# Packing the experts' last rows, two half tiles of two experts at a time

**Profile.** The page is one execution under the profiler, slowest core; times in us unless marked ns, Lnnn a source line. Parts: engine busy times, 40 slices in busy tenths (PEclk is TensorE's granted clock), DMA queues, the critical chain, the costliest instruction groups (busy, mean ns, idle before and its releaser), DMA issues.

```text
span 445.7 us, 13467 instructions
## 1 busy us (share of the span) xinstructions
PE 391.8 (88%) x4814; PEld 327.5 (73%) x4814; DVE 247.8 (56%) x922; ACT 215.4 (48%) x488; POOL 180.9 (41%) x266
## 2 busy tenths in 40 slices
PE   8669999999999999999998999966599999999800
PEld 7547778777777777877766888865489999999600
DVE  1335666777677777777787456721333333333345
ACT  1434466555655566655654465521355555555200
POOL 1111225354534544354443457631545555554300
PEclk9998999999999999999999999999999999999955
DMA  7973455434745466353531212111122222222189
GB/s 232 261 178 108 102 151 191 137 94 143 180 134 143 108 171 175 124 154 98 180 114 40 54 49 73 38 40 36 48 64 72 70 73 73 73 71 73 36 267 311
DMA packets 49501, 52.76 MB, mean 118 GB/s; under 512 B 16800, under 2 KB 36576, under 8 KB 49440
## 3 DMA queue, kind: packets, MB, share of 16 engines
q1 hardware_dynamic: 42512, 39.78, 31.3%
q0 software_dynamic: 4768, 10.28, 7.5%
q10 hardware_dynamic: 2176, 2.10, 1.5%
HBM read 42.65 MB, written 9.76 MB: 118 GB/s over the span
## 4 chain that ended last, share of the span: by engine, by line
PE 71%; DMA 13%; issue 5%; DVE 4%; ACT 2%; POOL 1%; SPq 1%; ACTq 1%; DVEq 0%; POOLq 0%
PE xa L1390 14%; PE sa L1209 6%; PE turn L1178 6%; PE sa L1441 5%; PE gp L1441 5%; DMA ctx_in<-in_ctx 5%; PE turn L1417 4%; PE xa L1282 4%; PE sa L1153 3%; PE xa L1209 3%; PE xa L1294 3%; PE sa L1251 3%; PE sa L1356 3%; DMA w<-choice_rows 2%; PE xa L1153 2%
## 5 line engine op out<-in xcount | busy, mean ns | idle before, releaser
L1390 PE MATMUL xa<-ctxT,ctx_in 128*128 128x128 f32 x624 | 79.1, 279 | 1.3 <-ACT ctxT L758 1.2
L1390 PEld LDWEIGHTS xa<-ctxT,ctx_in 128*128 128x128 f32 x624 | 77.4, 195 | 3.6 <-issue 1.6
L608 POOL DMA_INDIRECT choice_rows<-exp_scaled,ids x39 | 38.2, 980 | 60.8 <-DVE exp_scaled L1102 58.6
L645 ACT COPY ctxT<-turn 128x512 f32<-128x512 f32 x64 | 37.3, 589 | 23.6 <-PE turn L1178 23.6
L597 POOL DMA_INDIRECT ctxT<-normed_rows,ids x39 | 37.9, 972 | 24.6 <-DMA ids<-slots 14.1
L752 ACT COPY ctx_in<-w 128x1024 f32 x39 | 40.6, 1045 | 10.7 <-issue 7.3
L524 POOL TENSOR_TENSOR var_eps<-mean_var,eps 128x1 f32<-128x1 f32 x48 | 9.8, 204 | 87.6 <-DVE mean_var L787 85.7
L1087 DVE TENSOR_TENSOR ctxT<-xa,b_cols 128x512 f32<-128x512 f32 x39 | 26.9, 691 | 32.8 <-PE xa L1390 26.0
L1178 PE MATMUL turn<-cst,ctx_in 128*128 128x128 f32 x256 | 39.1, 278 | 4.2 <-DMA ctx_in<-in_ctx 3.3
L758 ACT COPY ctxT<-turn 128x256 f32<-128x256 f32 x39 | 14.5, 372 | 49.5 <-PE turn L1153 44.7
L568 POOL DMA_INDIRECT slots<-slot_row,place_slot x32 | 32.1, 1005 | 11.3 <-issue 10.3
(11 more groups left out here) (165 smaller groups left out, 816.8 us busy)
## 6 DMA issues: line engine op xcount, KB each, us to landing
ctx_in<-in_ctx SPq DMA_DIRECT2D x16, 1024.0 KB, 6.5
w<-in_W SPq DMA_DIRECT2D x16, 512.0 KB, 5.1
x_in<-in_x SPq DMA_DIRECT2D x16, 128.0 KB
ctx_last<-in_ctx SPq DMA_DIRECT2D x16, 128.0 KB
normed_rows<-xn SPq DMA_DIRECT2D x16, 128.0 KB, 2.1
w<-choice_rows ACTq DMA_DIRECT2D x8, 256.0 KB, 7.9
w<-choice_rows SPq DMA_DIRECT2D x8, 256.0 KB, 7.1
out<-x SPq DMA_DIRECT2D x8, 256.0 KB, 6.3
```

What stands on the lines that cost most here:

```text
L608: nc.gpsimd.indirect_dma_start(out=choice_rows, out_offset=bass.IndirectOffsetOnAxis(ap=ids[:, t.slot, 2:3], axis=0), in_=exp_scaled[:, t. ...
L645: nc.scalar.copy(ctxT[:, g.p, b, :, 0:S - 1], turn[(b + 1) // 2 % 2][:].rearrange("p (c k) -> p c k", c=DC)).then_inc(s["ctxT_ready"], 1)
L1390: last = mm(xa[t.pair][:, m * P:(m + 1) * P], w1_now[:, t.pair, k, m * P:(m + 1) * P], xgT[:, t.pair, k], start=(k == 0), stop=(k == DC - 1))
```

**Old kernel.**

| what | value |
|---|---|
| median of 3 runs | 446.85 us (441.24 to 447.09) |
| the profiled execution | 447.52 us, its span 445.7 us |
| TensorE busy in the span | 391.8 us (88%) |
| VectorE, ScalarE, GpSimd busy | 247.8, 215.4, 180.9 us |
| 330 to 410 us: TensorE / VectorE / ScalarE busy of each 10 us | 10.0 / 3.7 to 4.4 / 5.2 to 5.8 us |
| granted TensorE clock from 310 to 420 us | 1.00 |
| ReLU of a tile (ScalarE, L735) | 630 ns |
| copy of 128x256 turned rows (ScalarE, L758) | 372 ns |
| copy of 128x512 from PSUM (ScalarE, L645) | 589 ns |
| scaling by the gate (VectorE, L1102) | 353 ns |
| last ReLU, down-projections and scatters | 418.4 to 423.4 us |

**Reference program.**

```python
logits = x_flat @ gate_W                       # 2048 x 8
gates = jax.nn.softmax(logits, axis=-1)
tk_g, tk_i = jax.lax.top_k(gates, TOP_K)       # TOP_K = 2
tk_g = tk_g / (jnp.sum(tk_g, axis=-1, keepdims=True) + 1e-08)
cw = jnp.sum(jax.nn.one_hot(tk_i, E, dtype=x.dtype) * tk_g[..., None], axis=1)
out = x_flat
for e in range(E):                             # E = 8
    h = jax.nn.relu(x_flat @ W1[e] + b1[e])    # W1[e] 256 x 512
    out = out + cw[:, e:e + 1] * (h @ W2[e] + b2[e])   # W2[e] 512 x 256
```

**Modification.** The most full tiles that any routing is sure to have are 25 (FULL): 12 early ones and 13 later ones hold 128 rows of one expert as before. All that is left is cut into pieces of 64 rows, and 11 packed tiles hold two pieces each, which may belong to two experts; 36 tiles in all. In a packed tile the turned rows are the stationary operand (64 columns a piece) and the weights are the moving one: W1 of 512 columns and W2 of 256 columns, for each piece in its own half of the array's columns. The hidden layer comes out with rows on partitions, is copied to SBUF by ScalarE, turned by four more transposes, and then gets its bias from VectorE in two parts. The first piece's weights are read in place; the second piece's W1 is copied by ScalarE and its W2 by VectorE. A second table is made by VectorE at the first late tile. The loops over late tiles are written out. Other lines of the diff share semaphores to make room.

```diff
-TILES = (N * TOP - E) // P + E
+PART = 64
+PARTS = P // PART
+FULL = -(-(N * TOP - E * (P - 1)) // P)
+REST = N * TOP - FULL * P
+PACKED = -(-((REST + E * (PART - 1)) // PART) // PARTS)
+TILES = FULL + PACKED
...
+def parts(which):
+    return [(j, e, slice(j * PART, (j + 1) * PART)) for j, e in enumerate(which)]
...
         @block.scalar
...
+            def packed(t):
+                relu(t)
+                if t.index() + 1 < TILES:
+                    rows_out(tile(t.index() + 1))
+                if t.index() + 2 < TILES:
+                    expert_xT(tile(t.index() + 2))
+                    current_w1(tile(t.index() + 2))
+
+            def rows_out(t):
+
+                if not is_full(t):
+                    act.wait_ge(s["hid_ps"], t.count())
+                    nc.scalar.copy(hid_rows, xa[t.pair][:]).then_inc(s["hid_rows_ready"], 1)
...
         @block.vector
...
+            def part_hidden(t):
+
+                dve.wait_ge(s["hid_turned"], t.count(FULL))
+                for j, e, part in parts(part_experts[t.index()]):
+                    last = nc.vector.tensor_tensor(hid[:, t.pair, :, part].unsqueeze(1), turn[1][:].rearrange("p (c n) -> p c n", c=HID // P)[:, :, part].unsqueeze(1),
+                                                   b1_cols[:, bass.ds(e, 1)].unsqueeze(3).broadcast_to([P, 1, HID // P, PART]), ALU.add)
+                last.then_inc(s["hid_biased"], 1)
+
+            def second_w2(t):
+
+                part_experts[t.index()] = experts_of(t, mybir.EngineType.DVE)
+                nc.vector.tensor_copy(w2_now[:, t.pair].unsqueeze(1), w2[:, bass.ds(part_experts[t.index()][1], 1)]).then_inc(s["w2_ready"], 1)
+
+            def scaled(t):
+                wait(dve, scattered_out[t.pair], t.pair_visits(1) * 16)
+                nc.vector.tensor_scalar(exp_scaled[:, t.pair], exp_out[:, t.pair], ids[:, t.slot, 1:2].bitcast(F32), None, ALU.mult).then_inc(s["exp_scaled_ready"], 1)
+
+            def part_out(t):
+
+                dve.wait_ge(s["exp_ps"], t.count())
+                for j, e, part in parts(part_experts.pop(t.index())):
+                    last = nc.vector.tensor_tensor(exp_out[part, t.pair].unsqueeze(1), down_bank(t)[part, 0:D].unsqueeze(1), b2_rows[part, bass.ds(e, 1)], ALU.add)
+                last.then_inc(s["exp_out_ready"], 1)
+                dve.wait_ge(s["exp_out_ready"], t.count())
+                scaled(t)
...
+            def full(t):
+                if t.index() == EARLY:
+                    part_table()
+                following = tile(t.index() + 1)
+                if is_full(following):
+                    hidden(following)
                 expert_out(t)
+                if t.index() + 2 >= FULL:
+                    second_w2(tile(t.index() + 2))
+
+            def packed(t):
+                part_hidden(t)
+                if t.index() > FULL:
+                    part_out(tile(t.index() - 1))
+                    if t.index() + 1 < TILES:
+                        second_w2(tile(t.index() + 1))
...
         @block.tensor
...
+            def up_parts(t):
+
+                if t.index() == FULL:
+                    pe.wait_ge(w1_in, E * 16)
+                    pe.wait_ge(s["table_ready"], 3)
+                part_expert[t.index()] = first_expert(t)
+                pe.wait_ge(s["w1_ready"], t.count())
+                pe.wait_ge(s["xgT_ready"], t.count())
+                for k in range(DC):
+                    for j, w, part in parts((w1[:, bass.ds(part_expert[t.index()], 1), k], w1_now[:, t.pair, k].unsqueeze(1))):
+                        last = mm(xa[t.pair][part, :].unsqueeze(1), xgT[:, t.pair, k, part], w,
+                                  start=(k == 0), stop=(k == DC - 1), tile_position=(0, j * PART))
+                last.then_inc(s["hid_ps"], 1)
+
+            def turn_hidden(t):
+
+                pe.wait_ge(s["exp_out_ready"], EARLY)
+                if t.index() > FULL:
+                    pe.wait_ge(s["hid_biased"], t.index())
+                pe.wait_ge(s["hid_rows_ready"], t.count(FULL))
+                transposes(turn[1], hid_rows, HID // P).then_inc(s["hid_turned"], 1)
+
+            def down_parts(t):
+
+                pe.wait_ge(s["exp_out_ready"], t.count(2))
+                pe.wait_ge(s["hid_ready"], t.count())
+                pe.wait_ge(s["w2_ready"], t.count(FULL))
+                e = part_expert.pop(t.index())
+                for k in range(HID // P):
+                    for j, w, part in parts((w2[:, bass.ds(e, 1), k], w2_now[:, t.pair, k].unsqueeze(1))):
+                        last = mm(down_bank(t)[part, 0:D].unsqueeze(1), hid_relu[:, t.pair, k, part], w,
+                                  start=(k == 0), stop=(k == HID // P - 1), tile_position=(0, j * PART))
+                last.then_inc(s["exp_ps"], 1)
...
+            def packed(t):
+                turn_hidden(t)
+                if t.index() + 1 < TILES:
+                    up_parts(tile(t.index() + 1))
+                if t.index() + 2 < TILES:
+                    turn_rows(tile(t.index() + 2))
+                if t.index() > FULL:
+                    down_parts(tile(t.index() - 1))
...
-            pe.wait_ge(s["exp_out_ready"], EARLY)
             turn_rows(early(EARLY + 1))
-            tiles(pe, step)
+            tiles(full, packed)
+            down_parts(tile(TILES - 1))
```

More of the change, by code:

```diff
@@ L54 @@
 C_TILE = C_TOKEN + G * TOP * 2
-C_FULL = C_TILE + TABLE
-C_EARLIER = C_FULL + N // P
+C_FULL = C_TILE + SUBS
+C_QUARTER = C_FULL + N // P
+C_PARTS = C_QUARTER + SUBS
+C_EARLIER = C_PARTS + REST // PART
 C_UP_TO = C_EARLIER + P
@@ L129, in ring_visits, with ids_count @@
         return self.i * (LOOK // RING) + (self.c // RING + 1)
-    def slot_visits(self):
-        return self.i + (self.c // LOOK + 1)
+    def ids_count(self):
+        loads = (1 if n < FULL else PARTS for n in range(self.index() % LOOK, self.index() + 1, LOOK))
+        return 16 * sum(loads)
     def pair_visits(self, before=0):
@@ L138, in ahead, with tiles @@
         return Tile(self.i, self.c + n)
[L141 to L150, removed]
+def tiles(full, packed):
+    for n in range(EARLY, FULL):
+        full(tile(n))
+    for n in range(FULL, TILES):
+        packed(tile(n))
 def wait(engine, semaphore, value):
@@ L181, in early, with tile, is_full @@
     return Tile(0, n)
+def tile(n):
+    return Tile(n // LOOK, n % LOOK)
+def is_full(t):
+    return t.index() < FULL
+def parts(which):
+    return [(j, e, slice(j * PART, (j + 1) * PART)) for j, e in enumerate(which)]
 def run(*steps):
@@ L315, in perceiver_layer @@
         row_skip = sb("row_skip", [1, E])
+        taken = sb("taken", [1, E + 1])
+        late_end = sb("late_end", [1, E])
+        late_skip = sb("late_skip", [1, E])
+        rest = sb("rest", [1, E])
+        taken_gain = sb("taken_gain", [1, E])
+        rest_parts = sb("rest_parts", [1, E, REST // PART])
+        part_count = sb("part_count", [1, E])
+        part_end = sb("part_end", [1, E])
+        part_skip = sb("part_skip", [1, E])
+        part_start = sb("part_start", [1, SUBS])
         early_count = sb("early_count", [1, E])
@@ L350, in perceiver_layer, with experts_of @@
         exp_bank = [sa[2], gp]
-        def turn_bank(t):
-            return turn[0] if isinstance(t.i, int) and t.index() < EARLY else turn[t.pair]
         def down_bank(t):
-            return turn[1] if isinstance(t.i, int) and t.index() < EARLY else exp_bank[t.pair]
+            return turn[1] if t.index() < EARLY else exp_bank[t.pair]
+        def experts_of(t, engine):
+            first = FULL + (t.index() - FULL) * PARTS
+            return nc.values_load_multi_w_load_instructions(table[0:1, 0, first:first + PARTS], engines=(engine,), min_val=0, max_val=E - 1)[1]
         consts_in, xw_in, xb_in, sw_in, rows_in = (sem(n) for n in ("consts_in", "xw_in", "xb_in", "sw_in", "rows_in"))
@@ L476, in _, with load_ids, load_part_ids @@
             pipeline(sp, slot)
-            def first_slot(t):
-                return sp.value_load(table[0:1, 1, bass.ds(t.index(), 1)], min_val=0, max_val=SLOTS - P)
-            def load_ids(t, first):
+            def load_ids(t):
+                first = sp.value_load(table[0:1, 1, t.index():t.index() + 1], min_val=0, max_val=SLOTS - P)
                 sp.dma_start(ids[:, t.slot], slots[bass.ds(first, P)]).then_inc(ids_loaded[t.slot], 16)
+            def load_part_ids(t):
+                first = FULL + (t.index() - FULL) * PARTS
+                _, rows = nc.values_load_multi_w_load_instructions(table[0:1, 1, first:first + PARTS], engines=(mybir.EngineType.SP,),
+                                                                   min_val=0, max_val=SLOTS - PART)
+                for j, row, part in parts(rows):
+                    sp.dma_start(ids[part, t.slot], slots[bass.ds(row, PART)]).then_inc(ids_loaded[t.slot], 16)
             load_expert(group(15))
@@ L494, in _ @@
                 sp.wait_ge(sm, 16 * TOP * G // 2)
```

(122 more changed lines are left out.)

106 lines of the change are left out of this document (57 added, 49 removed).

**Predicted.** A two-tile loop through VectorE and ScalarE was to set the pace: packed tiles about 58 us in place of 51, less 0.6 for a dropped wait and an allowance for overlap, so +5 us: 452 us, range 443 to 461.

**Effect.** New time over old: 1.0236, so slower.

| | before | after |
|---|---|---|
| median of 4 runs | 446.88 us (441.24 to 447.09) | 455.5 us (453.13 to 458.01) |
| ratio | | 1.0236, 95% interval 1.0184 to 1.0289 |
| the profiled execution, its span | 447.52, 445.7 us | 457.08, 455.3 us |
| down-projection of the last early-made step to the last one of all (the stretch that the change rewrites) | 370.85 to 421.2, 50.35 us | 370.09 to 430.57, 60.48 us |
| from there to the end of the span | 24.5 us | 24.7 us |

What follows compares the result with a forecast made beforehand.

Steps and rivals of the forecast that it cites:

- The loop: Packed tiles: from a down-projection through VectorE, ScalarE and the up-projection to a later down-projection, 10.6 us for two tiles.
- VectorE's part: After each down-projection: adding biases, scaling, copying the second expert's W2, adding hidden biases; 3.6 us with the handover.
- ScalarE's part: After VectorE, in program order: ReLU 0.63, 512-wide copy 0.59, row copy 0.37, W1 with register load 1.3 us.
- TensorE's part: Up-projection that needs the copied W1, a transpose pair and a down-projection: 3.9 us more.
- The forecast price: Whole kernel: the change costs +5 us, giving 452 us; within 2% of before was given 0.64.
- single durations that may overlap: Packed-tile chain: built of single durations, so it may be too long; worth 1.4 us off.
- the dropped wait gives back 0.6: Before the thirteenth tile: a wait is dropped by the change, saving 0.6 us.
- The step that gave the packed tiles 58 us: Eleven packed tiles, first short and last draining alone: about 58 us in place of 51 to the last down-projection.
- The other side: ScalarE and VectorE keep up, TensorE runs packed tiles at 4.35 us, kernel about 443 us; no separate chance given.
- The table work: New second-table work on VectorE: falls where TensorE waits for gathered rows; no size given.

**Why the prediction was right about the loop and wrong about its price.**

**Main cause, shown.** The packed tiles are paced by a loop two tiles long through three engines, not by TensorE. After a down-projection VectorE drains it, loads two registers, copies the second expert's W2 and adds the hidden biases; ScalarE follows in program order with ReLU, the hidden rows, the turned rows and W1; only then can the up-projection two steps on begin. It began 6.44 us after the down-projection, and two tiles took 10.62 us. With nothing changed but ScalarE's order (W1 and the hidden rows copied ahead of the ReLU, whose input comes last) a tile took 4.70 us in place of 5.31, the rewritten stretch 53.5 in place of 60.5 us, and the kernel 448.95 us, 1.0128 times the time before in place of 1.0236.

**The loop was forecast; that its period was met so closely is partly luck.** The prediction added the loop from single durations: 6.7 us from a down-projection to the up-projection that needs its W1 (the terms that it names add up to 6.5), 3.9 us more to the end of the next down-projection, 10.6 us for two tiles. Measured were 6.44, 4.18 and 10.62 us. VectorE's part took 3.95 us (386.60 to 390.55) in place of 3.6, as the copy of W2 and its two register loads cost 0.86 and 0.89 us in place of 0.7 and 0.6. ScalarE's part took 2.32 us (390.58 to 392.90) in place of 2.9: each of its operations began about 0.1 us before the end of the one ahead, and the register load for W1 cost no time. TensorE's part took 0.28 us more than forecast, half of it at the row transposes and the handover behind them. These errors cancel. VectorE, busy for half of the time, was named as a part of the loop; a second copy of W2 on it lengthened two tiles to 11.21 us.

**The forecast price failed.** It said about 58 us for the packed tiles in place of 51 for the full ones, took 2 us off again and came to +5 us, 452 us, most likely within 2%. The stretch took 60.5 us in place of 50.4, +10.1, and the kernel 455.5 us, +8.6 by the medians and 1.0236 by the ratio. Three terms were mis-sized:
- The step "single durations that may overlap", worth 1.4 us off, was wrong. Durations did overlap on ScalarE, by about 0.3 us in a loop of 10.6, but VectorE and TensorE took more than they were given, and two tiles took the full 10.62 us. There was nothing to take off.
- The step "the dropped wait gives back 0.6" was wrong. TensorE made the transposes of the fourteenth tile earlier, and then waited longer for the gathered rows of the fifteenth (2.54 us in place of 1.61): GpSimd issues that gather behind the last early scatter, and the transposes follow it after 2.8 to 2.9 us in both traces (320.67 to 323.48 before, 318.13 to 321.02 after). That the traces still differ by half a microsecond in favour of the change outside the rewritten stretch is no credit to this step: after was 2.5 us ahead there and lost 1.5 us to a down-projection at half clock (3.46 in place of 1.99 us).
- The step that gave the packed tiles 58 us fell 2.5 us short, mainly as it left out the clock. TensorE stood idle for 1.98 us in the second packed step, and the up-projection behind it ran at half clock (granted 0.53), 3.47 in place of 1.87 us. The Trainium skill (TensorE: Matmul & The Clock Gate, part 1) describes an idle state at 1.2 GHz and a busy one at 2.4 GHz; the nearly doubled duration agrees. With that idle time filled by small matmuls this up-projection ran at the full clock and two tiles still took 10.61 us; in that trace the last down-projection ran at half clock instead, and the stretch stayed at 60.5 us. The last packed tile, alone, took 6.8 us (423.78 to 430.57) where a step of the loop takes 5.3; two short steps of 4.8 us, the first and the tenth, gave 1 us back.

**The other side did not come, and would not have been a gain.** The rival had TensorE run packed tiles at 4.35 us and the kernel at 443 us. Freed from the loop a step takes 4.70 us: the four extra transposes hold it for 0.59 us, and the row transposes with the handover for 0.37, in place of the 0.44 and 0.22 that were forecast. Then 11 x 4.70 = 51.7 us stand against 14 x 3.73 = 52.2 us for full tiles. Three tiles fewer bring TensorE half a microsecond at best, and the last packed tile, which waits 2.2 us for its biases and ReLU with nothing behind it, takes that back: the stretch of 53.5 us is still 3.2 us longer than before. Waits of 0.8 and 0.4 us in the second packed step, and a last down-projection partly at half clock (2.8 in place of 1.95 us), are in it too.

**The table work was placed rightly.** VectorE made the second table from 317.7 to 321.6 us, while TensorE waited until 321.02 us for gathered rows, and the next up-projection followed its down-projection without a wait.

What stays open is why single executions of one kernel differ by several microseconds. Traces that run the same program up to the thirteenth tile are up to 4.7 us apart when they reach it (293.2 to 297.9 us); some part of the rest may be where the half clock falls.

**What to carry to other kernels.**

A packing saves only if its step, times the number of steps that are left, beats the old one on the engine that paces: here 36 tiles cost that engine as much as 39. Then add up the loop through the other engines from the result of one step to the step that needs it; with two buffers it may last two steps, and where it is longer it sets the pace, whatever the busy shares say. Take its terms from distances between starts in a trace where one is to be had, register loads included, and leave room for stretches at half clock behind its waits. In each engine's program order, put what waits for old results ahead of what waits for the newest one.

**What was not expected of the hardware.**

- Filling idle gaps need not rid a run of half clock: with two gaps filled, both stretches behind them ran at the full clock, and in the one trace taken the half clock fell on the last down-projection (3.6 us in place of 1.95). The mean granted clock of the traced executions was 0.962 with and without the filling. The wait of 2.30 us ahead of that down-projection was the same in both; without the filling the full clock followed it.
- With W1 copied ahead of the ReLU, the up-projection came 0.87 to 1.02 us after the start of transposes of the hidden rows that had waited, and 0.59 us after those that had not, so there a stall cost 0.3 to 0.4 us beyond its idle time.
- VectorE's copy of 128x1024 took 0.86 us alone and 0.67 us right behind another copy of the same source.
